# One-core graph layer: reordered unit stage, later zero stores, and an unread bf16 product before each sum product

**Profiler page.** One profiled execution on the slowest core, in us unless ns is written; L12 is line 12 of the kernel. 1 busy time (PEld: TensorE's weight loads), 2 busy tenths in 40 slices (PEclk: granted clock), 3 DMA queues, 4 the chain that ended last, 5 costly groups with the idle time before them and its releaser, 6 DMA issues.

```text
span 1356.1 us, 17973 instructions
## 1 busy us (share of the span) xinstructions
PE 682.4 (50%) x5076; PEld 655.1 (48%) x5076; DVE 1018.0 (75%) x3025; ACT 637.7 (47%) x2331; POOL 844.7 (62%) x820
## 2 busy tenths in 40 slices
PE   2456866656566666566614999999930000000000
PEld 1456766555566656556614999999930000000000
DVE  4878766676766667767595778878858999999657
ACT  4458877666655565443601000000017777677435
POOL 5267777673561773777100888887877677776770
PEclk9869897777767776776765555555555555555555
DMA  3567997687777865665100112212267999999655
GB/s 101 157 193 237 281 294 218 193 276 249 232 246 251 247 215 154 198 228 180 50 27 29 58 60 71 73 59 71 61 221 257 348 348 357 354 354 345 235 204 184
DMA packets 157076, 268.35 MB, mean 198 GB/s; under 512 B 33836, under 2 KB 90053, under 8 KB 156976
## 3 DMA queue, kind: packets, MB, share of 16 engines
q1 hardware_dynamic: 120850, 211.57, 47.1%
q0 software_dynamic: 26656, 27.40, 7.8%
q10 hardware_dynamic: 9470, 28.23, 5.2%
HBM read 175.14 MB, written 94.65 MB: 199 GB/s over the span
## 4 chain that ended last, share of the span: by engine, by line
PE 30%; DVE 23%; POOL 17%; issue 13%; ACT 10%; DMA 5%; SPq 1%; DVEq 0%; POOLq 0%
POOL out_dram L562 17%; ACT relu_row L806 10%; PE psT L765 6%; PE psH L784 6%; PE psC L784 6%; DVE stats L953 6%; PE psT L596 5%; PE psH L607 3%; DVE hot L1076 3%; DVE h_row L983 2%; DMA nodes_a<-a_row 2%; PE psC L607 2%; PE psX L686 2%; DMA out_dram<-rows,scatter_idx 2%; DVE rows L976 2%
## 5 line engine op out<-in xcount | busy, mean ns | idle before, releaser
L562 POOL DMA_INDIRECT out_dram<-rows,scatter_idx x394 | 441.5, 1121 | 204.3 <-issue 131.7
L528 POOL DMA_INDIRECT rows<-in_x_dram,src_idx x394 | 379.5, 963 | 126.5 <-issue 119.2
L806 ACT ACTIVATE relu_row<-x_in,shift 128x64 f32<-128x64 f32 x784 | 193.1, 336 | 47.7 <-DVE var L959 46.4
L596 PE MATMUL psT<-ident,relu_row 128*128 128x128 f32 x589 | 118.5, 362 | 141.7 <-ACT relu_row L806 141.7
L596 PEld LDWEIGHTS psT<-ident,relu_row 128*128 128x128 f32 x589 | 93.0, 187 | 156.6 <-ACT relu_row L806 151.8
L799 ACT COPY relu<-psT 128x896 f32<-128x896 f32 (+1 forms) x85 | 76.3, 898 | 145.1 <-PE psT L596 142.5
L864 ACT COPY carry_row<-psT 14x68 f32<-14x68 f32 (+1 forms) x29 | 5.9, 205 | 268.8 <-PE psT L772 268.8
L607 PE MATMUL psC<-w_pair,relu 128*128 128x136 f32 (+1 forms) x672 | 120.0, 352 | 0.0
L607 PEld LDWEIGHTS psC<-w_pair,relu 128*128 128x128 f32 x672 | 117.6, 264 | 0.0
L607 PE MATMUL psH<-w_pair,relu 128*128 128x136 f32 (+1 forms) x674 | 108.0, 326 | 0.0
L607 PEld LDWEIGHTS psH<-w_pair,relu 128*128 128x128 f32 x674 | 105.4, 239 | 0.0
(11 more groups left out here) (198 smaller groups left out, 1388.2 us busy)
## 6 DMA issues: line engine op xcount, KB each, us to landing
hot<-step_dst SPq DMA_DIRECT2D x74, 512.0 KB, 6.8
x_in<-in_x_dram SPq DMA_DIRECT2D x55, 448.0 KB, 4.8
nodes_h<-h_row SPq DMA_DIRECT2D x55, 448.0 KB
out_dram<-zeros SPq DMA_DIRECT2D x55, 448.0 KB
y_h<-nodes_h SPq DMA_DIRECT2D x55, 448.0 KB, 6.1
y_agg<-out_dram SPq DMA_DIRECT2D x55, 448.0 KB, 7.0
y_x<-in_x_dram SPq DMA_DIRECT2D x55, 448.0 KB, 5.2
out_dram<-y_out ACTq DMA_DIRECT2D x55, 448.0 KB, 6.7
```

The costliest lines, as they stand in the source:

```text
L528: nc.gpsimd.indirect_dma_start(out=to, out_offset=None, in_=table, in_offset=bass.IndirectOffsetOnAxis(ap=index, axis=0)).then_inc(done, 16)
L562: nc.gpsimd.indirect_dma_start(out=out[:, :], out_offset=bass.IndirectOffsetOnAxis(ap=scatter_idx[:, j:j + 1], axis=0), in_=rows[:, j, 0:F ...
L596: last = nc.tensor.transpose(psT[:, m * P:(m + 1) * P], flat(relu_row[:, q % 2, 2 * m:2 * m + 2, :]), ident[:, :])
L806: last = nc.scalar.activation(relu_row[:, q % 2, j, :], unit_slot(q)[:, j, :], ACT.Relu, bias=shift[:, q % 4, j:j + 1], scale=2.0)
```

**Old kernel.**

| what | value |
|---|---|
| median of three | 1350.56 us |
| profiled execution, its time | 1357.88 us |
| its span | 1356.1 us |
| granted TensorE clock, mean | 0.636 |
| unit stage | 0 to about 680 us |
| softmax weights | about 680 to 720 us |
| chunk stage on PE | about 720 to 977 us |
| y stage | about 980 us to the end |

**Task.**

```python
h = relu(layernorm(x))                                # per node, no gain, no bias
hw = (h @ W_node).reshape(n, 4, 16)
attn = (hw*attn_src).sum(-1)[src] + (hw*attn_dst).sum(-1)[dst] + edge_attr @ W_edge
attn = where(attn >= 0, attn, 0.2 * attn)
attn = exp(attn - segment_max(attn, dst)[dst])        # the maximum is at least 0
attn = attn / (segment_sum(attn, dst)[dst] + 1e-8)
out = segment_sum(hw[src] * attn[:, :, None], dst)    # 100,000 x 64
return x + layernorm(out + hw) * gamma + beta
```

**Patch.**

- In the unit stage DVE makes the one-hot blocks ahead of `scale` instead of behind it, and takes the pairs later; the loads of the blocks move from SP's queue to ACT's, and the blocks get four more buffers late in the stage.
- The stores of zeros into the output move from beside each node store to behind them, from block 40 on.
- `link_segments` (the comparisons of neighbouring `dst`) moves from the weights stage into the unit stage, and the first `match_keys` ahead of the exponentials.
- The keys are float32 instead of bfloat16 (the loads of `key_rows` are twice as large), and `y_x`, `y_out` and `y_sq` now share their space with `same`, so that the loads of x wait for the last sums.
- In the chunk stage, PE runs a bf16 product of 394 columns ahead of each sum product; its result in `psX` is read by nobody.

```diff
-    ROWS_AT = 1
+    ROWS_AT = 3
+    MORE_SLOTS = 4
+    LINK_AT = 81
...
-        keys = sb("keys", [P, NT], bf16)
+        keys = sb("keys", [P, NT])
+        ballast = sb("ballast", [P, NT], bf16)
...
             for u in range(NU + 2):
                 ...
                 if u >= 2:
                     store_nodes(u - 2)
-                    clear_out(u - 2)
...
-            for b in range(4 * quads, BLOCKS):
-                load_local(b)
+            for u in range(NU):
+                if u % 2 == 0:
+                    sp.wait_ge(block_done, min(BLOCKS, 40 + u * 34 // NU))
+                clear_out(u)
...
                 v = u - 2
                 if v >= 0:
+                    if v == 0:
+                        sp.wait_ge(summed, SU)
...
             for c in range(SU):
-                if c + 1 < SU:
+                if c and c + 1 < SU:
                     take_tails(c + 1)
                 ...
                 for j in range(tiles(c)):
+                    nc.tensor.matmul(psX[:, 0:NT], ballast[:, 0:P], ballast[:, 0:NT], start=True, stop=True)
                     last = nc.tensor.matmul(..., same[:, c % SAME_SLOTS, j, :], rows[:, U * c + j, :], start=True, stop=True)
                 last.then_inc(summed, 1)
+                if c == 0:
+                    take_tails(1)
...
+            loads = {23: [1]}                      # on ACT's queue
+            for q, n in halves.items():
+                if n:
+                    loads[q + 1] = [n + 1] if n < SPARE_FROM else [n + 1, n + 2] if n == SPARE_FROM else [n + 2]
...
             for q in range(UNITS):
+                if q in halves:
+                    t, second = divmod(halves[q], 2)
+                    if second and t < GROUPS:
+                        split_low(t)
+                    for b in half_blocks(halves[q]):
+                        make_hot(b)
                 scale(q)
                 ...
                 if q in halves:
                     half_group(*divmod(halves[q], 2))      # now take_pair without make_hot
+                if q == LINK_AT:
+                    link_segments()
...
+            match_keys(0)
             for g in range(GR):
                 dve.wait_ge(exps_ready, g + 1)
                 V.memset(score[:, g, :, 0:1], 0.0).then_inc(weights_ready, 1)
```

More of the change, by code:

```diff
@@ L84, in gnn_layer_kernel @@
     step_a = nc.dram_tensor("step_a", [GROUPS * P, H * P], f32, kind="Internal").ap()
-    key_table = nc.dram_tensor("key_table", [GR * P, P], bf16, kind="Internal").ap()
+    key_table = nc.dram_tensor("key_table", [GR * P, P], f32, kind="Internal").ap()
     tiles_a = nodes_a.rearrange("(i n) h -> i (n h)", n=P)
@@ L137, in gnn_layer_kernel @@
         early = ExitStack()
+        spare = ExitStack()
+        more_hot = sb("more_hot", [P, MORE_SLOTS, BLK * P], bf16, scope=spare)
+        spare.close()
         x_in = sb("x_in", [P, X_SLOTS, U, F], scope=early)
@@ L169, in gnn_layer_kernel @@
         key_f = sb("key_f", [P, GR, P], scope=opening)
-        key_b = sb("key_b", [P, GR, P], bf16, scope=opening)
         junk = sb("junk", [P, GR * P], bf16, scope=opening)
@@ L186, in gnn_layer_kernel @@
         peak = sb("peak", [P, GR, H, P], scope=bulk)
+        line_f = sb("line_f", [P, GR * P + 1], scope=bulk)
+        line_r = sb("line_r", [P, GR * P + 1], scope=bulk)
         peak_r = sb("peak_r", [P, GR, H, P], scope=bulk)
@@ L190, in gnn_layer_kernel @@
         same_last = sb("same_last", [P, GR, P], scope=bulk)
-        line_f = sb("line_f", [P, GR * P + 1], scope=bulk)
-        line_r = sb("line_r", [P, GR * P + 1], scope=bulk)
         bulk.close()
@@ L197, in gnn_layer_kernel @@
         final = ExitStack()
-        key_rows = sb("key_rows", [P, 2, U, P], bf16, scope=final)
-        same = sb("same", [P, SAME_SLOTS, U, P], scope=final)
+        key_rows = sb("key_rows", [P, 2, U, P], scope=final)
+        sums = ExitStack()
+        same = sb("same", [P, SAME_SLOTS, U, P], scope=sums)
+        sums.close()
+        y_x = sb("y_x", [P, 3, U, F], scope=final)
+        y_out = sb("y_out", [P, 2, U, F], scope=final)
+        y_sq = sb("y_sq", [P, U, F], scope=final)
         carry_row = sb("carry_row", [U, 2, G], scope=final)
@@ L202, in gnn_layer_kernel @@
         y_agg = sb("y_agg", [P, 3, U, F], scope=final)
-        y_x = sb("y_x", [P, 3, U, F], scope=final)
-        y_out = sb("y_out", [P, 2, U, F], scope=final)
-        y_sq = sb("y_sq", [P, U, F], scope=final)
         y_var = sb("y_var", [P, 2, U], scope=final)
@@ L264, in gnn_layer_kernel @@
         a_split = sem("a_split")
-        local_in = [sem(f"local_in{s}") for s in range(LD_SLOTS)]
+        local_in = [sem(f"local_in{s}") for s in range(LD_SLOTS + MORE_SLOTS)]
         hot_ready = sem("hot_ready")
@@ L333, in flat, with half_blocks, hot_tile, uses @@
             return ap.rearrange("p r f -> p (r f)")
+        def half_blocks(n):
+            return range(4 * (n - 1), min(4 * n, BLOCKS)) if n else range(0)
+        SPARE_FROM = 10
+        place_of, owner, ahead = {}, {}, {}
+        for n in range(2 * GROUPS + 2):
+            for b in half_blocks(n):
+                free = range(LD_SLOTS + (MORE_SLOTS if n > SPARE_FROM else 0))
+                s = min(free, key=lambda s: owner.get(s, -1))
+                place_of[b], ahead[b], owner[s] = s, owner.get(s, -1), b
+        def hot_tile(b):
+            s = place_of[b]
+            return hot[:, s] if s < LD_SLOTS else more_hot[:, s - LD_SLOTS]
+        def uses(b):
+            return sum(1 for c in range(b + 1) if place_of[c] == place_of[b])
         def nodes_stored(u, s):
@@ L388, in load_attr @@
                                  bass.AP(edge_attr.tensor, at, [[TE * ED, b - a], [1, n]])).then_inc(attr_in[i % ATTR_SLOTS], 16)
[L390 to L398, removed]
             sp.wait_ge(pads_set, 4)
@@ L427, in clear_out @@
                     .then_inc(zeroed, 16)
-            quarters, quads = 0, 0
-            slots = sorted(halves)
+            quarters = 0
             for u in range(NU + 2):
@@ L453, in _ @@
                     quarters += 1
-                while 4 * quads < BLOCKS and u < NU and place[u] >= (slots[quads] + 2 if quads else 22):
-                    for b in range(4 * quads, 4 * quads + 4):
-                        load_local(b)
-                    quads += 1
                 if u == 9:
-                    sp.wait_ge(prep_taken, 1)
-                    sp.dma_start(key_table.rearrange("(g p) c -> p g c", p=P), key_b[:, :, :]).then_inc(keys_stored, 16)
-                if u == 16:
+                    sp.wait_ge(prep_ready, 1)
+                    sp.dma_start(key_table.rearrange("(g p) c -> p g c", p=P), key_f[:, :, :]).then_inc(keys_stored, 16)
+                if u == 18:
                     sp.wait_ge(local_ready, 1)
@@ L686, in find @@
                             last = nc.tensor.matmul(psX[:, bank + step * SPLIT * H:bank + (step + 1) * SPLIT * H],
-                                                    hot[:, b % LD_SLOTS, k * P:(k + 1) * P],
+                                                    hot_tile(b)[:, k * P:(k + 1) * P],
                                                     split[:, :, :, i * 2 * BLK + step].rearrange("p s h -> p (s h)"),
@@ L830, in copy_found, with load_local @@
                 act.dma_start(step_a[t * P:(t + 1) * P, :], found_row[:, t % 2, :]).then_inc(found_stored[t % 2], 16)
+            def load_local(b):
+                if b == 0:
+                    act.wait_ge(local_stored, 16)
+                if place_of[b] >= LD_SLOTS and ahead[b] < 0:
+                    for s in range(2):
+                        act.wait_ge(h_stored[s], nodes_stored(NU - 1, s))
+                if ahead[b] >= 0:
+                    act.wait_ge(block_done, ahead[b] + 1)
+                act.dma_start(hot_tile(b), step_dst[b * BLK:(b + 1) * BLK, :].rearrange("k c -> (k c)").partition_broadcast(P))\
+                    .then_inc(local_in[place_of[b]], 16)
+            loads = {23: [1]}
+            for q, n in halves.items():
+                if n:
+                    loads[q + 1] = [n + 1] if n < SPARE_FROM else [n + 1, n + 2] if n == SPARE_FROM else [n + 2]
             relu_root(0)
@@ L837, in _ @@
                     copy_turned(q + 1)
+                for n in loads.get(q, []):
+                    for b in half_blocks(n):
+                        load_local(b)
                 if q + 2 < UNITS:
@@ L1008, in prepare_dst @@
                 last.then_inc(prep_ready, 1)
-                dve.wait_ge(prep_ready, 1)
-                V.tensor_copy(key_b[:, :, :], key_f[:, :, :])
                 dve.wait_ge(prep_turned, 1)
                 V.tensor_copy(keys[:, :], psX[:, 0:NT])
+                V.tensor_copy(ballast[:, :], psX[:, 0:NT])
                 V.tensor_copy(scatter_idx[:, :], psX[:, BANK:BANK + NT]).then_inc(prep_taken, 1)
@@ L1073, in make_hot @@
             def make_hot(b):
-                dve.wait_ge(local_in[b % LD_SLOTS], 16 * (b // LD_SLOTS + 1))
```

(39 more changed lines are left out.)

**Effect.** Change in run time: -3.4%.

The changed kernel takes 1307.03 us (median of four, 1304.61 to 1309.47), the kernel before 1352.20 us in all its runs beside it: a ratio of 0.9655, 95% interval 0.962 to 0.9689. That is 45 us less.

What follows compares the result with a forecast made beforehand. POOL's scatters were taken to set the end, so an earlier chunk stage shifts it equally. One-hots 25, zeros 15, links and first match 6 sum to 46 us, the product next to nothing: 1306 us, range 1272 to 1352.

Steps and rivals of the forecast that it cites:

- The scatters set the end: Chunk stage: POOL scatters until about 1320 us, 1.46 us each; starting the stage earlier shifts the end by as much.
- One-hots 25 us: Late unit stage: one-hots made ahead of the scaling fill the 38.5 us DVE idles there, taken as 25 us.
- Zeros 15 us: Unit stage: zeros (25 MB) gone from the crowded first 450 us, DMA slices at 6 to 9 tenths; another 15 us.
- Links and first match 6 us: Links and the first match leave the weights stage, which saves 6 us.
- The product: Chunk stage: 394 ballast columns likelier than not raise the clock above 0.5; POOL's 20.7 us a chunk leave next to no gain.
- The other side: Chunk stage: clock stays 0.5, 130 us longer, y stage bounds, unit gain halves: about 1395 us; slower over 1%, 0.10.

**Why the prediction was right in its sum, and wrong in its three terms.**

The forecast was 1306 us from three parts: an end set by POOL's scatters, a unit stage shorter by 46 us, and an added product that buys next to nothing. Measured were 1307.03 us against 1352.20.

**The main cause of the 45 us.** DVE makes the one-hot blocks in front of its scaling of a unit and not behind it. Each engine works in the order of its program, so the old order made PE wait for one-hots that DVE could have made while PE projected, and then DVE wait for the projection that PE had not begun. This one reordering, put alone into the kernel before, took it from 1354.07 to 1307.99 us (ratio 0.9651, interval 0.9623 to 0.968); undone alone in the changed kernel, it gave 1358.68 us. DVE's idle time ahead of the scalings, between 220 and 680 us, was 134.0 us before, 75.5 with the change, 74.4 with the reordering alone and 131.8 with it alone undone.

**The scatters set the end: right.** The prediction said that what starts the chunk stage earlier shifts the end by as much. From the first to the last scatter the kernel before took 574.1 us, the changed one 572.7, and in each about 38 us followed. With half of the scatters left out, the changed kernel ended at 1275.77 us. Most of the pace is POOL's own, 0.98 us for a scatter and 0.30 us between two: 504 of the 574 us, over 394. Some 54 us are scatters that took longer than 0.98 us beside DVE. In the kernel before, all 94 scatters of over 1.1 us ran beside a DVE `TENSOR_TENSOR` with both inputs in SBUF; the 247 that met none took 1.00 us at most. The POOL timeline of the kernel before shows two of them, while two such DVE instructions ran from 889.56 to 890.64 and from 890.56 to 892.58 us:

```profile
888.35 0.98 POOL L562 DMA_INDIRECT out_dram<-rows,scatter_idx  x1 [0.31 <-issue]
889.64 1.87 POOL L562 DMA_INDIRECT out_dram<-rows,scatter_idx  x1 [0.30 <-issue]
891.81 1.63 POOL L562 DMA_INDIRECT out_dram<-rows,scatter_idx  x1 [0.30 <-issue]
893.74 0.98 POOL L562 DMA_INDIRECT out_dram<-rows,scatter_idx  x1 [0.30 <-issue]
```

The two slow scatters ended 0.87 and 0.86 us behind the ends of those two DVE instructions. The Trainium skill, "SBUF — State Buffer", section "SBUF: two separate sides", says that DVE and GpSimd share a port pair under an exclusive lock: a DVE instruction with two inputs in SBUF and a GpSimd one that reads SBUF hold each other off, and the one that starts first keeps the pair for its whole length. The trace agrees as far as the 1.87 and 1.63 us go, against 0.98 us before and behind them; that it is this lock which holds the scatters is not shown, as no run here took those DVE instructions away.

**One-hots 25 us: the mis-sized term.** The prediction took 25 us out of 38.5 us in which DVE idles in front of its scalings between 540 and 680 us. The reordering was worth 46 us alone (1354.07 less 1307.99), and most of it came earlier. The unit stages of the kernel before and the changed one are level at the 29th unit scaled (221.6 and 220.9 us), 18 us apart at the 57th (432.1 and 414.1), 31 at the 70th (532.7 and 501.7) and 45.1 at the last (678.2 and 633.1). (Another trace of the old unit stage, that of the kernel with the product alone added, gives 24 us at the 70th and 38 at the last.) Ahead of the 70th node units still ran, up to the 68th, and one-hots were made in one unit of four; there most of the idle time is booked as "issue" and not as a wait for PE, and the prediction counted nothing. From the 70th on they are made in each unit, and this is the stretch that it counted: it brought 14 us, and 19 with the reordering alone. Of the idle time ahead of the scalings 34 us went there, but DVE then waited about 15 us more elsewhere, for the products' results and for its blocks to land.

**Zeros 15 us: the failed step.** The prediction gave another 15 us to taking the zeros out of the first 450 us, and so took a busy DMA share for a bound. With the zeros put back beside the node stores the kernel took 1304.74 us, against 1307.03 us with them moved; the intervals of the two ratios, 0.9591 to 0.9659 and 0.962 to 0.9689, overlap. From 100 to 200 us 0.70 of the DMA engines' time is busy in the changed kernel and 0.86 with the zeros back, and yet the 29th unit is scaled at 220.9 and 220.5 us.

**Links and first match 6 us: mostly moved, not removed.** From the last scaled unit to the first scatter the changed kernel needs 59.2 us and the one before 65.5, the 6 us of the prediction. Over all traces it is 59 to 62 us in the five kernels with these two parts and 65 to 66 in the three without. But with the reordering alone, which leaves both where they were, the last unit is scaled at 627.8 us and not at 633.1, and the first scatter starts at 692.5 against 692.2. That the comparisons cost late in the unit stage what they saved behind it would account for this, but it was not tried alone, and the end of the changed unit stage itself lies between 630.5 and 635.8 us in three traces of it.

**The product: right in what it does to the time, wrong in a chunk's length.** The prediction held it likelier than not that the clock would rise: with PE on the tile ends and sums alone the granted clock was 0.50 (1.2 GHz) from 800 to 880 us, and 0.91, mostly 2.4 GHz, with a product ahead of each sum. The Trainium skill, "TensorE: Matmul & The Clock Gate", section "What's actually happening", has a gate that lets TensorE run at 2.4 or at 1.2 GHz by how busy it has been. The trace agrees on the two levels; but PE's records filled 80 of 80 us at 0.50 and 70.6 of 80 at 0.91, so a full PE row in a profile does not tell which. A chunk went from 9.2 us to 8.8 and not to the 7 foreseen. At the high level PE's parts do come to about 7 us (1.9 for the tile ends and 4.9 for the sums), but only 11 of the 28 full chunks had it throughout their sums. In the others the clock fell for a part, and the sums took 6.5 us or more, against 6.2 without the product. The sums also wait for the row of the chunk before (24.7 us over all, in the row of the product), and DVE for its keys (10.9 us). Without the product the changed kernel took 1311.78 us (ratio 0.9673, interval 0.9624 to 0.9722, which takes in the changed kernel's 0.9655), and the product alone in the kernel before 1350.24 against 1352.64 (0.9965 to 1.0011).

**The other side.** The forecast had a kernel slower than before if the clock had stayed at 0.5, and let a chunk last up to about 11 us before the y stage became the bound. The clock rose, so this was not seen. The stretches at half clock show its price: there a tile's product and two passes took 0.65 us together, where the two passes alone take 0.43, so by estimate a chunk at half clock throughout would be 12.2 us (9.2 and 14 times 0.22). The y stage needs 329 us and not 300, and the slack is 31 us (1307.03 less 1275.77 with half of the scatters); over 28 chunks that is 1.1 us each, so that by estimate a chunk of 9.9 us would have been the limit. By the same estimate, at 12.2 us the last `divide` would come 95 us later than 938 us, and the kernel would end near 1362 us, slower than before. The margin was thinner than the prediction had it.

The path that sets the end was right; that the sum came out to 1 us was luck, as one term was 21 us too small and two, of 15 and 6 us, brought nothing that the time shows.

**What to carry to other kernels.**

Where two engines that work in order hand results back and forth, look for work that an engine does behind a wait and could do ahead of it: here two moved calls were worth 3.5%, and all the moved traffic, added buffers and raised clock around them nothing that could be measured. Before sizing such a move, read the idle time over the whole stage, that booked as "issue" too. A raised clock or a busy queue is worth nothing until the chain that sets the end runs through it, and a change of several parts needs each put in alone: three terms can be off and the sum still be right.

**What the runs showed of the hardware.**

An unread bf16 product of 394 columns in front of each pair of float32 passes took the granted clock from 0.50 to between 0.85 and 0.91 and made a chunk 3% to 5% shorter (8.9 and 8.8 us against 9.2), though it added 14 products to it. Where the high level lasted, the 28 passes took 4.9 us with their products; the passes alone took 6.2 us at half clock. The timeline of the changed kernel, product and passes, first at the high level, then at half clock:

```profile
822.11 0.34 PE L801 MATMUL psX<-ballast 128*128 128x394 bf16 x1 [0.82 <-DMA rows<-carry_row]
...
822.28 0.33 PE L802 MATMUL psH<-rows,same 128*128 128x68 f32 x2
...
822.46 0.33 PE L801 MATMUL psX<-ballast 128*128 128x394 bf16 x1
...
831.23 0.54 PE L801 MATMUL psX<-ballast 128*128 128x394 bf16 x1
...
831.89 0.54 PE L801 MATMUL psX<-ballast 128*128 128x394 bf16 x1
```

The records overlap, so the pace is read from their starts: one tile follows the next, product and two passes together, after 0.34 us at the high level and after about 0.65 us at half clock.

The first scatter of the changed kernel took 4.13 us, against 1.06 in the kernel before; the same 4.13 or 4.14 us showed in each kernel that had the new keys and reordered start of the chunk stage, and 1.06 in each that had not. In the changed kernel it started at 692.21 us, and up to 695.45 us DVE ran three instructions with two inputs in SBUF one behind the other; the scatter ended 0.89 us later. That fits the slow scatters above, but was not tried.
